# Shared expert's gate and up as one product, the down biases in the free rows of its down product, and row by row turns

**Profile.** One profiled execution on the slowest core, in us unless ns is written; L12 is line 12 of the kernel. 1 busy time (PEld: TensorE's weight loads), 2 busy tenths in 40 slices (PEclk: granted clock), 3 DMA queues, 4 the chain that ended last, 5 costly groups with the idle time before them and its releaser, 6 DMA issues.

```text
span 1038.0 us, 20686 instructions
## 1 busy us (share of the span) xinstructions
PE 1002.0 (97%) x5428; PEld 832.9 (80%) x5428; DVE 785.0 (76%) x2025; ACT 643.5 (62%) x1338; POOL 562.6 (54%) x634
## 2 busy tenths in 40 slices
PE   5999999999999999999999999998999999999998
PEld 4788888888888888888888888876777777777886
DVE  5778778677777777787867777785878778787764
ACT  1676666466666556766746666655766566667664
POOL 3655564455555355555535555532866566566664
PEclk9999999999999999999999999998999999999999
DMA  8100000000000000000000000004383483582580
GB/s 255 43 0 0 0 0 1 1 0 0 0 0 0 0 0 0 0 0 0 0 0 1 1 0 0 0 1 88 78 175 80 96 175 67 107 174 62 115 175 11
DMA packets 30535, 44.30 MB, mean 43 GB/s; under 512 B 3201, under 2 KB 13089, under 8 KB 30113
## 3 DMA queue, kind: packets, MB, share of 16 engines
q1 hardware_dynamic: 30496, 43.86, 18.9%
HBM read 41.23 MB, written 2.62 MB: 42 GB/s over the span
## 4 chain that ended last, share of the span: by engine, by line
PE 74%; DVE 9%; issue 7%; ACT 4%; DMA 3%; POOL 2%; DVEq 0%; SPq 0%; POOLq 0%; ACTq 0%
PE mixed L375 22%; PE turned L1326 10%; PE scores L375 9%; PE turned L375 7%; PE project L375 7%; PE scores L1316 6%; PE scores L1318 6%; PE scores L1317 5%; DMA kT_hl<-w_rows 2%; DVE pT_hl L669 2%; DVE probs L976 1%; DVE probs L989 1%; DVE probs L658 1%; ACT scores L1223 1%; ACT pT_hl L1201 1%
## 5 line engine op out<-in xcount | busy, mean ns | idle before, releaser
L490 POOL TENSOR_SCALAR probs<-probs,rtotal 128x512 f32<-128x512 f32 (+7 forms) x256 | 191.4, 751 | 182.3 <-DVE rtotal L663 180.2
L1087 ACT ACTIVATE pT_hl<-turned 128x512 fp32r<-128x512 f32 (+3 forms) x384 | 186.3, 486 | 157.5 <-PE turned L1326 157.5
L375 PE MATMUL mixed<-pT_hl,v_hl 128*128 128x512 f32 (+3 forms) x1152 | 276.0, 364 | 4.8 <-DVE pT_hl L669 2.1
L589 POOL TENSOR_TENSOR pT_hl<-probs,pT_hl 128x512 fp32r<-128x512 f32 x136 | 176.5, 1301 | 115.5 <-ACT pT_hl L1201 115.1
L669 DVE TENSOR_TENSOR pT_hl<-turned,pT_hl 128x512 fp32r<-128x512 f32 (+3 forms) x384 | 211.3, 554 | 32.4 <-ACT pT_hl L1087 30.1
L375 PEld LDWEIGHTS mixed<-pT_hl,v_hl 128*128 128x128 f32 x1152 | 179.2, 190 | 37.7 <-DVE pT_hl L669 21.6
L1326 PE MATMUL turned<-eye,probs 128*128 128x128 f32 x1152 | 183.6, 273 | 0.5 <-DVE pT_hl L669 0.5
L1079 ACT ACTIVATE probs<-probs,nmax 128x512 f32<-128x512 f32 (+6 forms) x224 | 160.2, 716 | 31.1 <-DVE nmax L658 31.1
L658 DVE CUSTOM_DVE_ANT_0 probs<-scores,mask_row 128x512 f32<-128x512 f32 (+6 forms) x224 | 152.9, 685 | 33.1 <-PE scores L1318 32.2
L1326 PEld LDWEIGHTS turned<-eye,probs 128*128 128x128 f32 x1152 | 142.2, 140 | 35.2 <-DVE pT_hl L669 7.2
L1316 PE MATMUL scores<-kT_hl,qT_hl 128*128 128x512 f32 (+5 forms) x384 | 146.0, 380 | 1.7 <-DVE kT_hl L790 0.9
(11 more groups left out here) (147 smaller groups left out, 1361.8 us busy)
## 6 DMA issues: line engine op xcount, KB each, us to landing
kT_hl<-w_rows SPq DMA_DIRECT2D x16, 512.0 KB, 6.0
qT_hl<-w_rows SPq DMA_DIRECT2D x16, 512.0 KB, 9.9
wo_hl<-w_rows SPq DMA_DIRECT2D x16, 512.0 KB, 13.7
arena<-w_rows SPq DMA_DIRECT2D x16, 512.0 KB, 16.3
out_dram<-x SPq DMA_DIRECT2D x8, 256.0 KB, 6.1
x<-in_L_attn_x_dram SPq DMA_DIRECT2D x3, 512.0 KB, 7.3
w<-in_L_ffn_Wg_dram SPq DMA_DIRECT2D x1, 1024.0 KB, 6.8
w<-in_L_ffn_Wu_dram SPq DMA_DIRECT2D x1, 1024.0 KB, 7.3
```

What stands on the lines that cost most here:

```text
L375: mm = pe.matmul(to, left[a], right[c], start=first and n == 0, stop=last and n == 2)
L490: pool.tensor_scalar(probs[:, at], probs[:, at], rtotal[:, i:i + 1], 1.0, ALU.mult, ALU.mult)\
L589: pool.tensor_tensor(act_hl[:, LO, z, :], hf[:, r, :], f32(act_hl[:, HI, z, :]), ALU.subtract)\
L1087: act.activation(pT_hl[:, HI, s % RING, at], turned[s % 2][:, at], ACT.Copy).then_inc(p_high, 1)
```

**Old kernel.**

- time, median of 3 (lowest to highest): 1039.48 us (1039.32 to 1039.6)
- profiled execution: own time, span: 1039.83 us, 1038.0 us
- granted TensorE clock over the span: 0.995
- busy over the span: TensorE 1002.0 us (97%), VectorE 785.0, ScalarE 643.5, GpSimd 562.6
- chain that ended last: TensorE 74%, VectorE 9%, issue 7%, ScalarE 4%, DMA 3%, GpSimd 2%
- TensorE busy in 560 to 640 us (attention): 79.50 of 80.00 us
- TensorE busy in 700 to 800 us (experts begin): 93.29 of 100.00 us
- TensorE busy in 800 to 900 us: 96.62 of 100.00 us; VectorE 78.94, GpSimd 61.28
- TensorE busy in 900 to 1000 us: 99.13 of 100.00 us; VectorE 73.78, GpSimd 60.84
- TensorE busy in 1000 to 1038 us: 32.86 of 38.00 us

**Reference program.**

```python
h = _layernorm(x) * (1 + ca) + sa
x = x + ga * attention(h)
h = _layernorm(x) * (1 + cb) + sb
aff = sigmoid(h @ Wr + br)                    # 32 experts
w_full = top 8 of aff, divided by their sum   # 0 elsewhere
shared = (silu(h @ Wg_s + bg_s) * (h @ Wu_s + bu_s)) @ Wd_s + bd_s
gate = silu(einsum('th,ehi->eti', h, Wg) + bg)
up = einsum('th,ehi->eti', h, Wu) + bu
down = einsum('eti,eih->eth', gate * up, Wd) + bd
x = x + gb * (shared + einsum('te,eth->th', w_full, down))
```

**Modification.** The shared expert's gate and up weights now lie side by side in the 128 columns of one product, written where up products go; ScalarE reads rows 0 to 63 and VectorE rows 64 to 127. Its hidden values take rows 64 to 127 of a new buffer `hf_last`, whose rows 0 to 31 hold the turned routing weights; the down weights of the 17th unit have `bd` in rows 0 to 31, zeros in 32 to 63 and `Wd_s` in 64 to 127. The bias matmul, the threefold copy of the weights and their own split go away. In `turn`, the four transposes of a step with j == 0 go from row block to row block, each behind its own wait. The lists of the expert tile's order are new.

```diff
-        weight3 = probs[:, 6 * HALF:6 * HALF + BLOCKS * 3 * EXPERTS].rearrange("p (k n) -> p k n", k=BLOCKS)
+        weight = probs[:, 6 * HALF:6 * HALF + BLOCKS * EXPERTS].rearrange("p (k e) -> p k e", k=BLOCKS)
+        hf_last = qT[:, :].rearrange("p (r t) -> p r t", r=2)
...
-                sp.dma_start(w3[:, m, PAIRS, 0:INNER], one).then_inc(ffn_in, 16)
-            sp.dma_start(w3[0:INNER, 2, PAIRS, :], Wd_s).then_inc(ffn_in, 16)
+                sp.dma_start(w3[:, 0, PAIRS, INNER * m:INNER * (m + 1)], one).then_inc(ffn_in, 16)
+            sp.dma_start(w3[INNER:, 2, PAIRS, :], Wd_s).then_inc(ffn_in, 16)
+            sp.dma_start(w3[0:EXPERTS, 2, PAIRS, :], bd).then_inc(ffn_in, 16)
...
+            pool.wait_ge(normed, BLOCKS * BATCH * HEADS)
+            pool.memset(qT[EXPERTS:INNER, :], 0.0).then_inc(last_cleared, 1)
+            pool.wait_ge(last_cleared, 1)
...
-            def split_weight(t, r, bank=misc_ps):
-                dve.wait_ge(weight_high, t + 1)
-                dve.tensor_tensor(weightT[EXPERTS:2 * EXPERTS, r, :], bank[EXPERTS:2 * EXPERTS, :],
-                                  f32(weightT[EXPERTS:2 * EXPERTS, r, :]), ALU.subtract).then_inc(weight_split, 1)
...
-                dve.wait_ge(up_mm, g + 1)
                 dve.wait_ge(act_split, CREDIT + g - 1)
                 if p == PAIRS:
                     dve.wait_ge(silu_done, g + 1)
+                    dve.scalar_tensor_tensor(hf_last[INNER:, r, :], up_ps[r][INNER:, :], b2[INNER:, 1, p:p + 1],
+                                             gs_last[INNER:, :], ALU.add, ALU.mult).then_inc(hidden, 1)
...
-                act.activation(w_row[:, r, :], bank[0:EXPERTS, :], ACT.Copy).then_inc(row_done, 1)
-                act.activation(weightT[:, r, :], bank[0:3 * EXPERTS, :], ACT.Copy).then_inc(weight_high, 1)
+                    act.wait_ge(act_split, CREDIT + UNITS * (t - 1))
+                act.activation(hf_last[0:EXPERTS, r, :], bank[0:EXPERTS, :], ACT.Copy).then_inc(row_done, 1)
...
+                if p == PAIRS:
+                    act.activation(gs_last[INNER:, :], up_ps[r][0:INNER, :], ACT.Silu,
+                                   bias=b2[0:INNER, 0, p:p + 1]).then_inc(silu_done, 1)
...
             def turn(n, s):
                 u, j = STEPS[s]
-                pe.wait_ge(normed, BLOCKS * n + 4 * (u + 1))
                 pe.wait_ge(p_split, CREDIT + NSTEP * n + s - 1)
-                for i in range(max(j, 4 * u), 4 * (u + 1)):
+                for i in reversed(range(max(j, 4 * u), 4 * (u + 1))):
+                    if j == 0:
+                        pe.wait_ge(normed, BLOCKS * n + PLACE[i] + 1)
                     mm = pe.transpose(turned[s % 2][:, P * (i - 4 * u):P * (i - 4 * u + 1)],
                                       probs[:, PROB_AT[i] + P * j:PROB_AT[i] + P * (j + 1)], eye[:])
                 mm.then_inc(p_turned, 1)
...
-                split3(pe, gate_ps[r][:], hl(w3_hl, 0, p), right).then_inc(gate_mm, 1)
+                split3(pe, up_ps[r] if p == PAIRS else gate_ps[r][:], hl(w3_hl, 0, p), right).then_inc(gate_mm, 1)
...
-                    pe.matmul(acc_ps[:], bd_hhl[:], weightT[:, q, :], start=True, stop=False)
                 pe.wait_ge(act_split, CREDIT + g + 1)
                 mm = split3(pe, acc_ps[:], hl(w3_hl, 2, p), [act_hl[:, a, slot(p), :] for a in (HI, LO)],
-                            first=False, last=(p == PAIRS)).then_inc(down_mm, 1)
+                            first=(p == 0), last=(p == PAIRS)).then_inc(down_mm, 1)
```

More of the change, by code:

```diff
@@ L84 @@
             ("low", 11), ("out", 1), ("ffn", 4), ("ffn", 5), ("k_sum", 0), ("ffn", 6), ("query", 0), ("k_low", 0),
-            ("k_sum", 1), ("k_low", 1), ("ffn", 7), ("query", 1), ("max", 3), ("max", 2), ("inverse", 3),
+            ("k_sum", 1), ("k_low", 1), ("query", 1), ("max", 3), ("max", 2), ("inverse", 3),
             ("v_low", 0), ("v_low", 1), ("y", 0), ("max", 1), ("max", 0), ("inverse", 2), ("inverse", 1), ("y", 1),
@@ L106 @@
 OLD_ROW = {"turn", "apply", "wo", "low", "high", "out", "y"}
[L108 to L114, removed]
@@ L115 @@
-DVE_TILE = [("gate", 0), ("hidden", 4), ("norm", 0), ("weigh", 5), ("norm", 1), ("hidden", 5), ("weigh", 6),
[L116 to L127, removed]
+PE_TILE = [("gate", 4), ("up", 4), ("gate", 5), ("gate", 6), ("up", 5), ("down", 1), ("down", 2), ("up", 6),
+           ("gate", 7), ("x2", 0), ("down", 3), ("down", 4), ("gate", 8), ("up", 7), ("logits", 0), ("down", 5),
+           ("gate", 9), ("up", 8), ("down", 6), ("gate", 10), ("up", 9), ("up", 10), ("down", 7), ("gate", 11),
+           ("gate", 12), ("up", 11), ("down", 8), ("up", 12), ("gate", 13), ("gate", 14), ("weights", 0), ("down", 9),
+           ("up", 13), ("down", 10), ("gate", 15), ("up", 14), ("down", 11), ("up", 15), ("gate", 16), ("down", 12),
+           ("gate", 0), ("gate", 1), ("up", 0), ("down", 13), ("gate", 2), ("down", 14), ("down", 15), ("up", 1),
+           ("down", 16), ("gate", 3), ("up", 2), ("out", 0), ("up", 3), ("down", 0)]
@@ new lines @@
+DVE_TILE = [("gate", 0), ("hidden", 4), ("norm", 0), ("weigh", 5), ("norm", 1), ("hidden", 5), ("weigh", 6),
+            ("hidden", 6), ("weigh", 7), ("br", 0), ("hidden", 7), ("top", 0), ("weigh", 8), ("hidden", 8),
+            ("weigh", 9), ("weigh", 10), ("hidden", 9), ("choose", 0), ("hidden", 10), ("weigh", 11), ("invert", 0),
+            ("share", 0), ("hidden", 11), ("weigh", 12), ("hidden", 12), ("weigh", 13), ("hidden", 13), ("share", 1),
+            ("weigh", 14), ("hidden", 14), ("weigh", 15), ("stats", 0), ("hidden", 15), ("hidden", 16), ("weigh", 0),
+            ("hidden", 0), ("weigh", 1), ("hidden", 1), ("weigh", 2), ("hidden", 2), ("weigh", 3), ("hidden", 3),
+            ("out", 0), ("weigh", 4)]
@@ new lines @@
+ACT_TILE = [("silu", 4), ("high", 3), ("silu", 5), ("high", 4), ("silu", 6), ("high", 5), ("silu", 7), ("x2", 0),
+            ("x2_high", 0), ("high", 6), ("silu", 8), ("affinity", 0), ("high", 7), ("silu", 9), ("silu", 10),
+            ("high", 8), ("high", 9), ("silu", 11), ("silu", 12), ("high", 10), ("high", 11), ("silu", 13),
+            ("weight", 0), ("high", 12), ("silu", 14), ("high", 13), ("silu", 15), ("high", 14), ("silu", 16),
+            ("silu", 0), ("high", 15), ("silu", 1), ("high", 16), ("high", 0), ("out", 0), ("silu", 2), ("silu", 3),
+            ("high", 1), ("high", 2)]
@@ L204, in bass_adaln_attention_moe @@
         br_rows = sb("br_rows", [P, EXPERTS])
-        bd3 = sb("bd3", [3 * EXPERTS, P])
-        bd_hhl = sb("bd_hhl", [3 * EXPERTS, P], F32R)
         bds = sb("bds", [P, 1])
@@ L234, in bass_adaln_attention_moe @@
         x2T_hl = hT_hl[:, :, :].rearrange("p a (r t) -> p a r t", r=2)
-        weightT = v_hl[0:3 * EXPERTS, 0, :].rearrange("p (r t) -> p r t", r=2)
-        w_row = wq[0:EXPERTS, :, :].rearrange("p (r h) d -> p r (h d)", r=2)
+        hf_last = qT[:, :].rearrange("p (r t) -> p r t", r=2)
         w_dram = nc.dram_tensor("w_rows", [BATCH * TILES, EXPERTS, HALF], F32)
@@ L321, in bass_adaln_attention_moe @@
         w_split_pool = sem("w_split_pool")
-        bd_high = sem("bd_high")
-        bd_split = sem("bd_split")
         row_done = sem("row_done")
+        last_cleared = sem("last_cleared")
         weighed = sem("weighed")
@@ L338, in bass_adaln_attention_moe @@
         weight_turned = sem("weight_turned")
-        weight_high = sem("weight_high")
-        weight_split = sem("weight_split")
         gate_mm = sem("gate_mm")
@@ L414, in _ @@
                 sp.dma_start(w3[:, m, 0:PAIRS, :], many).then_inc(ffn_in, 16)
-                sp.dma_start(w3[:, m, PAIRS, 0:INNER], one).then_inc(ffn_in, 16)
-            sp.dma_start(w3[0:INNER, 2, PAIRS, :], Wd_s).then_inc(ffn_in, 16)
+                sp.dma_start(w3[:, 0, PAIRS, INNER * m:INNER * (m + 1)], one).then_inc(ffn_in, 16)
+            sp.dma_start(w3[INNER:, 2, PAIRS, :], Wd_s).then_inc(ffn_in, 16)
+            sp.dma_start(w3[0:EXPERTS, 2, PAIRS, :], bd).then_inc(ffn_in, 16)
             for m, (many, one) in enumerate(((bg, bg_s), (bu, bu_s))):
                 sp.dma_start(b2[:, m, 0:PAIRS], many).then_inc(ffn_in, 16)
-                sp.dma_start(b2[0:INNER, m, PAIRS:UNITS], one).then_inc(ffn_in, 16)
+                sp.dma_start(b2[INNER * m:INNER * (m + 1), m, PAIRS:UNITS], one).then_inc(ffn_in, 16)
             sp.dma_start(bds[:], bd_s).then_inc(ffn_in, 16)
@@ L422, in _ @@
             sp.dma_start(br_rows[:], br.rearrange("(a e) -> a e", a=1).broadcast_to([P, EXPERTS])).then_inc(ffn_in, 16)
-            for c in range(3):
-                sp.dma_start(bd3[c * EXPERTS:(c + 1) * EXPERTS, :], bd).then_inc(ffn_in, 16)
             sp.wait_ge(wo_split, 1)
@@ L432, in spread_weights @@
                 sp.wait_ge(row_done, t + 1)
-                sp.dma_start(w_dram[t], w_row[:, t % 2, :]).then_inc(w_stored, 16)
+                sp.dma_start(w_dram[t], hf_last[0:EXPERTS, t % 2, :]).then_inc(w_stored, 16)
                 sp.wait_ge(w_stored, 16 * (t + 1))
```

(64 more changed lines are left out.)

**Outcome.** New time over old: 1.0063, so slower.

The changed kernel takes 1046.52 us (median of 4; 1044.37 to 1047.1) where the kernel before, run beside it, takes 1039.4 us: a ratio of 1.0063, 95% interval 1.0052 to 1.0075. It is slower by about 7 us. TensorE has 32 matmuls fewer and its busy time fell by 2.2 us, from 1002.0 to 999.8 us, and the span grew all the same. One of four executions of a kernel further down (the 128x96 form alone put back) ran at a granted clock of 0.56 and took 1599 us; its ratio and its time go by the other three.

What follows compares the result with a forecast made beforehand. The prediction took TensorE to bound the kernel in attention and experts. Its terms, 1039.5 - 7.4 + 1 + 1 = 1034.1 us, less about 0.6 us for a shorter expert start, gave 1033.5 us, range 1029 to 1042.

Steps and rivals of the forecast that it cites:

- VectorE and ScalarE lose an operation per tile, but they aren't what bounds it: In the expert tiles, one operation fewer per tile on each of these engines was given no time of its own.
- Matmuls taken out: 7.4 us off: In 8 expert tiles, dropping one up group (0.70 us) and one bias matmul (0.23 us) each saves 7.4 us.
- About 1 us for waits that the shorter stream lays open: In the expert part, above all the last tile, waits exposed by a shorter TensorE stream add about 1 us.
- Row by row turns: 1 us: In attention, 192 added waits in the turns, mostly passed while the group before runs, add 1 us in all.
- The strongest rival named: In attention's turns, 192 added waits cost 0.10 us each, 19 us, ending about 1052 us; slower by over 0.2%: 0.13.
- A shorter start of the expert part: 0.6 us: At the start of the expert part, dropping the copy and split of the biases gives back about 0.6 us.
- The sum: Whole kernel: 1039.5 - 7.4 + 1 + 1 = 1034.1 us, then about 0.6 us given back, so 1033.5 us.

**Why the prediction was wrong.**

The main cause: with the threefold copy gone, the VectorE operation that writes the routing weights became a contiguous 128x32 product with one factor per row, and in that form it waits for every GpSimd operation in its way. In three of the eight expert tiles four such operations took 3.35 us or more instead of the 0.97 us of the 128x96 form, and TensorE stood still for 2.9 us. With the 128x96 form put back alone, and nothing else, the kernel took 1033.9 us, a ratio of 0.9943 to the kernel before, where the changed kernel has 1.0063. That is 1.2%, about 12.5 us, for one line of VectorE. In the kernel before, the same operation cut to 128x32, and nothing else changed, cost 3.8 us.

**VectorE and ScalarE lose an operation per tile, but they aren't what bounds it.** This is the step that failed: it gave VectorE's side of the change no term at all. VectorE's busy share of under 80% said that its work on average had room. It did not say that an operation's time stays the same when its shape changes. The forecast took the narrower operation as less work. It is less work (232 against 306 ns when undisturbed), but it has to wait while a GpSimd operation runs, and the 128x96 form has not. VectorE hands TensorE its hidden values every 2 us or so, with one unit of slack. A delay of 2.4 us in it goes straight through.

**Matmuls taken out: 7.4 us off.** The forecast priced the shared expert's up product and the bias product at 0.93 us in each of eight tiles. That price is not what the runs show, tile by tile. With the 128x96 form put back, six of the seven tiles from 1 on became 0.8 to 1.7 us shorter and the last one kept its length, together 7.5 us less, but the first tile took about 2 us more. With the lists of before as well, the seven tiles became only 1.3 us shorter, and the kernel gained 0.1% (1038.1 us): the same matmuls were gone, and nearly nothing came of it. The merged product then shares a bank with the up products, and TensorE waits 1.5 us for VectorE to read it; where the rest went is open. So work taken from TensorE came off the time only with a new order of the work, and as the new order was not run without the merged products, no run divides the gain between the two. With the 128x96 form the whole kernel gained 5.9 us (3.8 to 8.0) and took 1033.9 us; that this is so near the forecast of 1033.5 us is partly luck. The forecast also read TensorE as busy for 96 to 99% of every stretch from 800 us on; in the last one, from 1000 to 1038 us, it is 86%.

**About 1 us for waits that the shorter stream lays open.** Placed rightly in part: the last tile lost its matmuls and kept its length, 33.3 us before and 33.4 after. Too small by far in the changed kernel, which has three holes of over 2.9 us and a fall of the clock behind two of them. After the hole of tile 3 the granted clock was 0.57 over 4 us, and 0.50 of full speed, the lower level (1.2 GHz), in the middle of them; in tile 5 it was 0.96 on the whole; in tile 1, with a hole as long, it stayed 1.00. Tile 1 takes 40.8 us and tiles 3 and 5 take 42.9 and 43.0, so the fall of the clock adds about 2 us to the hole each time.

**Row by row turns: 1 us.** Right in kind. With the turns of before put back the ratio is 1.0054 (1.0037 to 1.0071) against 1.0063 (1.0052 to 1.0075). Attention's last turns start at 700.5 us where they started at 699.9, but at 698.8 us with the new turns and the 128x96 form, and at 698.8 us with the turns of before put back. The strongest rival named, 0.10 us for each of 192 added waits, did not come about: the kernel ended on that side, but for another reason. Its price was misread. The 0.25 us to the next start was taken as that of a matmul behind a wait, but that matmul stands right behind transposes; the same matmul 0.54 us later, with no transposes in front, takes 0.15 us. Four transposes take 0.33 us from the first start to the fourth with the added waits and without them.

**A shorter start of the expert part: 0.6 us.** From the last turns of attention to the first routing weights it took 10.9 us before and 10.8 us after, so this term was 0.1 us.

**The sum** therefore missed one term of 12.5 us. The trace of before held a plain hint of it: the operation that normalises rows of 128 columns, 0.34 us alone, took up to 1.22 us beside a running GpSimd operation, and a copy of two columns took up to 1.13 us there and 0.17 us at another place.

The Trainium skill describes the mechanism. "SBUF — State Buffer", section "Who interferes with whom", says that VectorE in a 2-port mode and GpSimd take turns at one pair of ports, that whoever comes first keeps it for its whole instruction, and that `tensor_scalar` is among the operations that can enter such a mode. The trace agrees in its times: one 32-column operation takes up to 1332 ns where GpSimd's take 1.29 us. "VectorE: DVE Perf Modes", section "What auto-detection actually checks", makes the mode hang, for one source and a destination in SBUF, on outermost dimensions that are both even, or equal. One row of 32, 2 x 32 and one row of 128 waited here and 3 x 32 did not. This fits the even case; by the equal case 3 x 32 would wait too if both sides were laid out in three rows, and how the compiled instruction describes its destination no run here shows. That a port is what they share is the account of the Trainium skill; the runs show which forms wait for GpSimd and which do not.

What stays open: which single moves in the new lists bring the other 5 us that the 128x96 form gains with them, and whether they would bring them without the merged products.

**What to carry to other kernels.**

Making a VectorE operation smaller is a change of its form, and the form decides whether it may run beside GpSimd. When a diff touches such an operation on a path that feeds TensorE, look up in the trace what GpSimd does at that moment and whether like operations (small contiguous copies and products with a factor per row) are stretched to GpSimd's length; if so, keep a form that the trace shows undisturbed, or move it to where GpSimd is idle. A VectorE with 20% idle time still stops TensorE when one hand-over comes over 2 us late, and the clock can then add about 2 us more.

**What was not expected of the hardware.**

Writing 96 columns in three rows took 0.96 us for four operations beside running GpSimd operations; writing 64 in two rows took 3.38 us and 32 in one row 3.35 us at the same place. A kernel that writes a third of the columns there, and changes nothing else, was 3.8 us slower. Two holes of nearly the same length (2.95 us in tile 1, 2.93 us in tile 3) were followed by a full clock in one case and by 0.57 of it over the next 4 us in the other.
